# Third pair's weight slices ahead of head 1's copies, the rest of the weights behind them in stages

## The chip, the cores and the metric

The kernel runs on all 8 cores of one Trainium2 chip. Each core works alone on half of the query rows of one of four sequences. TensorE (PE) multiplies, VectorE (DVE), ScalarE (ACT) and GpSimd (POOL) work beside it, and SyncE (SP) issues nearly all transfers (DMAs). The metric is the device time of the slowest core in microseconds (us). "About 2%" is taken for what counts as a difference.

## The reference

One transformer block on x of 4 sequences x 1024 tokens x 128 features: causal attention of 16 heads of width 64, then a gated feed-forward layer.

```python
xn = layernorm(x)
q, k, v = (einsum('bsd,hed->bhse', xn, w) for w in (wq, wk, wv))
scores = where(causal, q @ k.T / sqrt(64), -1e9)
heads = softmax(scores) @ v
x = x + layernorm(concat(heads) @ wo.T)
xn = layernorm(x)
x = x + layernorm((silu(xn @ wg.T) * (xn @ wu.T)) @ wd.T)   # wg, wu, wd from integers / 127
```

## The kernel before

Everything is multiplied in float16 as a high and a low part: a float32 value is rounded to the high part, and the rounding error is kept as the low part. The program is fully unrolled, each engine with its own list in one fixed order, and semaphores between them. Heads are taken in turn (h = 0 to 15), two to a pair (u = 0 to 7). A head's scores come twice: "s" items (max_scores, L660 to L695) give the row maxima, five banks to a head, which DVE reduces (row_max, L1085); "st" items (scores, L697 to L724) give the transposed scores, five slots to a head, which ACT turns into exponentials (exp: p_f at L924, p_hi at L927). "pv" items (values, L726 to L757) multiply them with v. The table ITEMS sets the order on PE and ACT, and POOL follows it.

POOL does two things in the main loop: for each slot the low part p_lo = p_f - p_hi (split, L1317 to L1323), and, at slots that the table POOL_WEIGHTS names, a 128x128 slice of the weights w (0 is wq, 1 is wk, 2 is wv) of pair u in three instructions: scaling (L1311), high part (L1313), low part (L1315). Its order there is: wk of pair 2; slots (0,0) and (0,1); wq of pair 2; slots (0,2) to (0,4); wv of pair 2; slot (1,0); **wv of pair 3**; slot (1,1); wk of pair 3; slots (1,2) to (1,4); wq of pair 3; then the slots of head 2. PE multiplies wv of pairs 2 and 3 together, in the item v(1,0), so v(1,0) waits for both. Pair 3's wv is thus the first of the later slices that anything needs. The item pv(1,1) waits for the low parts of the slots (1,2) and (1,3).

SP's list is one queue: first x and the weights of pairs 0 and 1, then the constant rows of the first two operand buffers (spare(0), spare(1): 384 and 256 KB each, L490 and L493), then three loads with the weights of pairs 2 to 7 (384 KB each, L507), then two copies inside the core's memory that give head 1 duplicates of its keys and queries (L511, L513; 128 KB each), for which the item s(1,2) waits on PE; then, for each pair u from 1, ten copies that stack keys and queries (L537 to L560), and late_loads(u): for u = 1 the constant rows of the third buffer (spare(2)). POOL waits for all three weight loads ahead of wk of pair 2 (L1359 and L1360).

Of the kernel before, what the change touches and what calls it, by code (L numbers as in the profile page):

```python
# [28 lines left out]
P = 128  # L29
# [82 lines left out]
FIRST_WEIGHTS = [1, 0, 2]  # L112
# [111 lines left out]
def build(nc, xk, xo, wq, wk, wv, wo, wg, wu, wd, ident_in, aux_q, aux_k, key_cols, key_ones, out):  # L224
    ctx = ExitStack()

    def sb(name, shape, dt):
        return ctx.enter_context(nc.sbuf_tensor(name, shape, dt))
# [4 lines left out]
    def sem(name):  # L233
        return ctx.enter_context(nc.semaphore(name))

    with ctx:

        x_sb = sb("x_sb", [P, TILES, DIM], F32)
        w_raw = sb("w_raw", [P, 4, PAIRS, P], F32)
# [100 lines left out]
        x_in = [sem("x_in0"), sem("x_in1")]  # L340
        w_first_in = [sem(f"w_first_in{w}") for w in range(3)]
        w_second_in = [sem(f"w_second_in{w}") for w in range(3)]
        w_in = [sem(f"w_in{w}") for w in range(4)]
        xo_in, f_in, const_in, key_in = (sem(n) for n in ("xo_in", "f_in", "const_in", "key_in"))
        spare_in = [sem(f"spare_in{b}") for b in range(K_BUFS)]
# [37 lines left out]
        def misc_at(*task):  # L383
            return MISC.index(task)

        def lo_count(n):

            return LOW_ORDER.index(MISC[n]) + 1
# [88 lines left out]
        @block.sync  # L477
        def _(sp):

            for g in range(2):  # L480
                sp.dma_start(x_sb[:, g * 4:(g + 1) * 4, :].rearrange("p t d -> p (t d)"), xk[:, g * CH:(g + 1) * CH]
                             ).then_inc(x_in[g], 16)
            sp.dma_start(ident[:, :], ident_in).then_inc(const_in, 16)
            for w in FIRST_WEIGHTS[1:]:
                sp.dma_start(w_raw[:, w, 0, :], (wq, wk, wv)[w][:, 0:P]).then_inc(w_first_in[w], 16)

            def spare(b):

                two = slice(2 * b, 2 * b + 2)
                sp.dma_start(qs_all[HEAD:P, two, 1:4, :].rearrange("p n q c -> p n (q c)"),  # L490
                             aux_q.rearrange("p q c -> p (q c)").unsqueeze(1).to_broadcast([HEAD, 2, 3 * ROWS])
                             ).then_inc(spare_in[b], 16)
                sp.dma_start(ks_all[HEAD:P, two, 1, :], aux_k.unsqueeze(1).to_broadcast([HEAD, 2, SEQ])  # L493
                             ).then_inc(spare_in[b], 16)

            def second(w):
                sp.dma_start(w_raw[:, w, 1, :], (wq, wk, wv)[w][:, P:2 * P]).then_inc(w_second_in[w], 16)

            second(1)
            second(0)  # L500
            second(2)
            spare(0)
            sp.dma_start(key_cols_sb[:, :], key_cols).then_inc(key_in, 16)
            sp.dma_start(key_ones_sb[:, :], key_ones).then_inc(key_in, 16)
            spare(1)
            for w in FIRST_WEIGHTS:
                sp.dma_start(w_raw[:, w, 2:, :].rearrange("p u c -> p (u c)"), (wq, wk, wv)[w][:, 2 * P:]  # L507
                             ).then_inc(w_in[w], 16)

            sp.wait_ge(misc_hi, misc_at("kd", 1, 1) + 1)  # L510
            sp.dma_start(ks[0][1][0:HEAD, 1, :], ks[0][1][0:HEAD, 0, :]).then_inc(copied_in, 16)  # L511
            sp.wait_ge(misc_hi, misc_at("qd", 1, 0) + 1)
            sp.dma_start(qs[0][1][0:HEAD, 1:3, :], qs[0][1][0:HEAD, 0, :].unsqueeze(1).to_broadcast([HEAD, 2, ROWS])  # L513
                         ).then_inc(copied_in, 16)

            def late_loads(u):

                if u == 1:
                    spare(2)
                elif u == 2:  # L520
                    sp.dma_start(w_raw[:, 3, :, :].rearrange("p u c -> p (u c)"), wo).then_inc(w_in[3], 16)
                elif u == 3:
                    for f, src in enumerate((wg, wu, wd)):
                        sp.dma_start(f_int[:, f, :], src).then_inc(f_in, 16)
                elif u == 4:
                    sp.dma_start(xo_sb[:, 0:BLOCKS, :].rearrange("p i d -> p (i d)"), xo).then_inc(xo_in, 16)

            for u in range(1, PAIRS):
                b = u % K_BUFS
                if u >= K_BUFS:  # L530
                    sp.wait_ge(st_ready, (2 * (u - K_BUFS) + 2) * NS)

                def rows(h):
                    return slice(h * HEAD, (h + 1) * HEAD)

                def keys_high(h):
                    sp.dma_start(ks[b][h][0:HEAD, :, :], k_hi[rows(h), u % 2, :].unsqueeze(1).to_broadcast([HEAD, 2, SEQ])  # L537
                                 ).then_inc(k_stacked[b][h], 16)

                def keys_low(h):  # L540
                    sp.dma_start(ks[b][h][HEAD:P, 0, :], k_lo[rows(h), u % 2, :]).then_inc(k_stacked[b][h], 16)

                def queries_high(h):
                    q = q_hi[rows(h), u % 2, :]
                    sp.dma_start(qs[b][h][0:HEAD, 0:3, :], q.unsqueeze(1).to_broadcast([HEAD, 3, ROWS])
                                 ).then_inc(q_stacked[b][h], 16)
                    sp.dma_start(qs[b][h][HEAD:P, 0, :], q).then_inc(q_stacked[b][h], 16)

                sp.wait_ge(misc_hi, misc_at("k", u, 1) + 1)
                keys_high(0)  # L550
                sp.wait_ge(misc_lo, lo_count(misc_at("k", u, 1)))
                keys_low(0)
                sp.wait_ge(misc_hi, misc_at("q", u, 0) + 1)
                queries_high(0)
                keys_high(1)
                keys_low(1)
                queries_high(1)
                sp.wait_ge(misc_lo, lo_count(misc_at("q", u, 0)))
                for h in range(2):
                    sp.dma_start(qs[b][h][0:HEAD, 3, :], q_lo[rows(h), u % 2, :]).then_inc(q_lo_stacked[b][h], 16)  # L560
                late_loads(u)

            for m in range(2):
                sp.wait_ge(out_ready, m + 1)
                sp.dma_start(out[:, 2 * m * DIM:(2 * m + 2) * DIM],
                             out_sb[:, 2 * m:2 * m + 2, :].rearrange("p i d -> p (i d)")).then_inc(out_done, 16)
            sp.wait_ge(out_done, 32)
# [308 lines left out]
        def _(act):  # L876
# [25 lines left out]
            def misc(kind, u, half):  # L902
                n = misc_at(kind, u, half)
                act.wait_ge(misc_filled, n + 1)
                if kind == "m":
                    wait_m_dst(act, u)
                    nc.scalar.copy(m_dst(u, slice(P, 3 * P)), misc_bank(n)[HEAD:HEAD + 1, 0:2 * P]
                                   ).then_inc(misc_hi, 1)
                    return
                wait_misc_dst(act, kind, u)  # L910
                (hi, _), scale = misc_dst(kind, u, half)
                nc.scalar.activation(hi, misc_src(n, kind), ACT.Copy, scale=scale).then_inc(misc_hi, 1)  # L912
                if (kind, u, half) in STAGED:
                    rows = slice(HEAD, P) if kind == "kd" else slice(0, HEAD)
                    nc.scalar.activation(stage(kind, u, half)[rows, :], misc_src(n, kind)[rows, :], ACT.Copy,
                                         scale=scale).then_inc(staged, 1)
# [359 lines left out]
        def _(pool):  # L1276
# [30 lines left out]
            def weights(w, u):  # L1307

                n = POOL_ORDER.index((w, u)) + 1
                raw, hi, lo = w_raw[:, w, u, :], w_hi[:, w, u, :], w_lo[:, w, u, :]  # L1310
                gp.tensor_scalar(raw, raw, W_SCALE, 0.0, ALU.mult, ALU.add).then_inc(w_scaled, 1)  # L1311
                pool.wait_ge(w_scaled, len(FIRST_WEIGHTS) + n)
                gp.tensor_copy(hi, raw).then_inc(w_hi_done, 1)  # L1313
                pool.wait_ge(w_hi_done, n)
                gp.tensor_tensor(lo, raw, hi, ALU.subtract).then_inc(w_lo_done, 1)  # L1315
# [24 lines left out]
            def second_weights(w):  # L1340
                pool.wait_ge(w_second_in[w], 16)
                weights(w, 1)
# [13 lines left out]
            gp.tensor_tensor(xv_hi[:, :], xT_hi[:, 0, :], key_cols_sb[:, :], ALU.mult).then_inc(xv_made, 1)  # L1356
            gp.tensor_tensor(xv_lo[:, :], xT_lo[:, 0, :], key_cols_sb[:, :], ALU.mult).then_inc(xv_made, 1)
            gp.tensor_copy(v_ext[:, :, :, 2 * HEAD].rearrange("p b t -> p (b t)"), key_ones_sb[:, :]).then_inc(ones_made, 1)
            for w in FIRST_WEIGHTS:  # L1359
                pool.wait_ge(w_in[w], 16)  # L1360
            weights(1, 2)
            pending = None
            for item in ITEMS:
# [89 lines left out]
```

## Time and profile before

| what | value |
|---|---|
| times of two runs | 161.64 and 164.71 us, median 163.18 us |
| the profiled execution | 159.35 us |
| its span, slowest core (core 3) | 157.6 us |
| spans of all cores | 155.3 to 157.6 us |
| PE, DVE, ACT, POOL busy | 90%, 86%, 78%, 73% of the span |
| granted TensorE clock, mean over the span | 0.986 to 0.993 of full speed |
| DMA in the first six of the page's 40 slices | 5, 7, 9, 9, 9, 5 tenths busy |

The page shows one execution on the slowest core; a number in brackets behind a row of a timeline is the idle time of the engine ahead of that instruction, and what ended it. All starts are counted from the start of the span on that core. Where the word "lands" stands, it is the issue plus the time from issue to landing that the DMA view gives.

### The profile page before, as it was taken

Reading aid. Unit: us, or ns where it says so; the run is one execution under the profiler, and the core shown is the slowest. Engines: PE = TensorE matmul, PEld = TensorE weight load, DVE = VectorE, ACT = ScalarE, POOL = GpSimd, SP = SyncE. Lnnn points to the kernel's source line nnn. Section 1 sums busy time; section 2 is a strip of 40 time slices with the busy share of each in tenths; the row PEclk is TensorE's granted clock in tenths of the full one; section 3 lists DMA queues with packets and bytes.
Section 4 is the critical chain, followed back from the end, with each engine's and each line's share of the span. In section 5 each row is a group of like instructions: output and inputs, shape, how many; then the busy total and the mean of one; then the engine's idle time right before and its main releaser. Section 6 shows DMA issues by size and latency. Waiting matters only on the chain.

```text
span 157.6 us, 5332 instructions; the slowest of 8 cores (155.3 to 157.6 us)
## 1 busy us (share of the span) xinstructions
PE 142.1 (90%) x1971; PEld 104.7 (66%) x1971; DVE 135.2 (86%) x362; ACT 123.2 (78%) x267; POOL 114.9 (73%) x167
## 2 busy tenths in 40 slices
PE   7989758899998999999999989999999999996940
PEld 2343337478867886886788768878877888752720
DVE  2888978998989898989889798979899966979883
ACT  3158769978988989996999799979988999532751
POOL 0568969899969997998799899968777963014162
PEclk9999999999999999999999999999999999999996
DMA  5799957789709751970393069007800000000001
GB/s 130 155 202 189 283 116 176 157 197 211 189 20 209 168 147 39 212 175 18 78 214 83 4 139 210 23 4 160 200 15 4 0 4 0 4 0 0 6 0 67
DMA packets 12426, 16.57 MB, mean 105 GB/s; under 512 B 1712, under 2 KB 7984, under 8 KB 12400
## 3 DMA queue, kind: packets, MB, share of 16 engines
q1 hardware_dynamic: 12256, 16.16, 45.3%
q8 instruction: 16, 0.26, 0.6%
q14 instruction: 10, 0.08, 0.2%
q10 hardware_dynamic: 144, 0.07, 0.1%
HBM read 5.60 MB, written 0.26 MB: 37 GB/s over the span
## 4 chain that ended last, share of the span: by engine, by line
PE 56%; DVE 18%; ACT 9%; issue 6%; DMA 6%; POOL 2%; POOLq 0%; DVEq 0%; ACTq 0%
PE st_ps L719 8%; PE st_ps L721 6%; PE s_ps L691 5%; PE o_ps L755 4%; PE o_ps L751 4%; PE o_ps L752 4%; DMA qs_all<-qs_all 3%; DVE part_max L1085 3%; PE s_ps L693 3%; ACT p_hi L927 3%; DMA x_sb<-xk 2%; PE misc_ps L588 2%; PE misc_ps L591 2%; PE misc_ps L589 2%; DVE bst L997 2%
## 5 line engine op out<-in xcount | busy, mean ns | idle before, releaser
L1322 POOL TENSOR_TENSOR p_lo<-p_f,p_hi 128x448 f16<-128x448 f32 (+1 forms) x73 | 77.1, 1075 | 11.6 <-ACT p_hi L927 11.3
L1085 DVE TENSOR_REDUCE part_max<-s_ps 128x1 f32<-128x512 f32 (+1 forms) x80 | 53.9, 684 | 2.2 <-PE s_ps L693 1.5
L924 ACT ACTIVATE p_f<-st_ps 128x448 f32<-128x448 f32 (+1 forms) x80 | 46.5, 582 | 8.7 <-PE st_ps L722 8.3
L927 ACT ACTIVATE p_hi<-st_ps 128x448 f16<-128x448 f32 (+1 forms) x80 | 46.9, 586 | 0.0
L719 PE MATMUL st_ps<-qs_all,ks_all 128*128 128x512 f16 (+7 forms) x128 | 32.9, 285 | 1.4 <-DVE qs_all L1045 0.7
L752 PE MATMUL o_ps<-v_ext,p_hi 128*128 128x64 f16 x300 | 33.0, 193 | 0.0
L751 PE MATMUL o_ps<-v_ext,p_hi 128*128 128x65 f16 x300 | 32.9, 192 | 0.0
L755 PE MATMUL o_ps<-v_ext,p_lo 128*128 128x65 f16 x300 | 29.9, 194 | 0.0
L721 PE MATMUL st_ps<-qs_all,ks_all 65*128 65x448 f16 (+6 forms) x112 | 29.1, 274 | 0.0
L751 PEld LDWEIGHTS o_ps<-v_ext,p_hi 128*128 128x128 f16 x300 | 27.8, 98 | 1.6
L752 PEld LDWEIGHTS o_ps<-v_ext,p_hi 128*128 128x128 f16 x300 | 26.1, 97 | 2.4
L755 PEld LDWEIGHTS o_ps<-v_ext,p_lo 128*128 128x128 f16 x300 | 24.0, 97 | 0.0
L722 PE MATMUL st_ps<-qs_all,ks_all 128*128 128x64 f16 x128 | 23.5, 193 | 0.0
L691 PE MATMUL s_ps<-ks_all,qs_all 128*128 128x512 f16 (+1 forms) x64 | 20.5, 325 | 2.5 <-DMA qs_all<-qs_all 1.6
L722 PEld LDWEIGHTS st_ps<-qs_all,ks_all 128*128 128x128 f16 x128 | 12.6, 98 | 5.2
L693 PE MATMUL s_ps<-ks_all,qs_all 128*128 128x128 f16 x128 | 14.9, 218 | 0.4 <-DVE part_max L1085 0.4
L719 PEld LDWEIGHTS st_ps<-qs_all,ks_all 128*128 128x128 f16 x128 | 11.9, 97 | 3.9 <-issue 1.4
L1282 POOL TENSOR_TENSOR rstd<-veps,minus_half 128x2 f32<-128x2 f32 (+1 forms) x6 | 4.8, 807 | 12.4 <-DVE veps L1010 11.3
L1062 DVE SCALAR_TENSOR_TENSOR k_lo<-misc_ps,k_hi 128x512 f16<-128x512 f32 x13 | 9.0, 689 | 3.5 <-ACT k_hi L912 3.4
L693 PEld LDWEIGHTS s_ps<-ks_all,qs_all 128*128 128x128 f16 x128 | 10.0, 97 | 2.5 <-DVE part_max L1085 0.7
L721 PEld LDWEIGHTS st_ps<-qs_all,ks_all 65*128 65x128 f16 x112 | 10.8, 97 | 0.9
L1062 DVE SCALAR_TENSOR_TENSOR v_ext<-misc_ps,v_ext 128x512 f16<-128x512 f32 x13 | 8.9, 686 | 2.8 <-ACT v_ext L912 2.8
(220 smaller groups left out, 336.3 us busy)
## 6 DMA issues: line engine op xcount, KB each, us to landing
ks_all<-k_hi SPq DMA_DIRECT2D x14, 256.0 KB, 3.3
qs_all<-q_hi SPq DMA_DIRECT2D x14, 192.0 KB, 3.3
ks_all<-k_lo SPq DMA_DIRECT2D x14, 128.0 KB, 3.1
qs_all<-aux_q SPq DMA_DIRECT2D x3, 384.0 KB, 6.2
qs_all<-q_hi SPq DMA_DIRECT2D x14, 64.0 KB, 2.9
qs_all<-q_lo SPq DMA_DIRECT2D x14, 64.0 KB, 2.3
ks_all<-aux_k SPq DMA_DIRECT2D x3, 256.0 KB, 7.4
x_sb<-xk SPq DMA_DIRECT2D x2, 256.0 KB, 4.1
```

Source lines behind the costliest of these rows:

```text
L691: last = mm(o[:, 0:full * P], q[:, 0, rows], k[:, 0, t0 * P:(t0 + full) * P], start=True, stop=True)
L693: last = mm(o[:, (t - t0) * P:(t - t0 + 1) * P], q[:, 1 + t % 2, rows], k[:, 1, t * P:(t + 1) * P], start=True, stop=True)
L719: mm(o, k[:, 0, key], q[:, 0, q0:ROWS], start=True, stop=False)
L721: mm(o[:, GROUP:], k[0:HEAD + 1, 1, key], q[0:HEAD + 1, 3, q1:ROWS], start=False, stop=False)
L722: last = mm(o[:, 0:GROUP], k[:, 1, key], q[:, 3, q0:q1], start=False, stop=True)
L751: mm(o, chunk(p_hi, t), value(t)[:, HEAD:2 * HEAD + 1], start=start, stop=False)
L752: mm(o[:, 0:HEAD], chunk(p_hi, t), value(t)[:, 0:HEAD], start=False, stop=False)
L755: return mm(o, chunk(p_lo, t), value(t)[:, HEAD:2 * HEAD + 1], start=False, stop=stop)
L924: nc.scalar.activation(p_f[:, j, 0:SLOT_WIDTH[j]], scored, ACT.Exp)
L927: nc.scalar.activation(slot_part(p_hi, h, j), scored, ACT.Exp).then_inc(exp_done, 1)
L1085: nc.vector.tensor_reduce(part_max[:, h % 2, cols], s_ps[:, n % 2, 0:len(parts) * keys].rearrange("p (i k) -> p i k", k=keys), AX_X, ALU.m ...
L1322: gp.tensor_tensor(slot_part(p_lo, h, j), p_f[:, j, 0:SLOT_WIDTH[j]], slot_part(p_hi, h, j), ALU.subtract).then_inc(lo_done["pool"], 1)
```

## The change

The three loads of 384 KB are cut. The slice of pair 2 (64 KB for each of wk, wq, wv) stays where they were, ahead of head 1's copies, and gets semaphores of its own (w_third_in). The slices of pairs 3 to 7 (320 KB each) follow later: wk's right behind the copies, wq's and wv's in late_loads(1), wq's ahead of spare(2) and wv's behind it. POOL's one wait for all three loads becomes a wait in front of each slice for the load that carries it.

```diff
             for w in FIRST_WEIGHTS:
-                sp.dma_start(w_raw[:, w, 2:, :].rearrange("p u c -> p (u c)"), (wq, wk, wv)[w][:, 2 * P:]
+                sp.dma_start(w_raw[:, w, 2, :], (wq, wk, wv)[w][:, 2 * P:3 * P]).then_inc(w_third_in[w], 16)
+
+            def remaining(w):
+                sp.dma_start(w_raw[:, w, 3:, :].rearrange("p u c -> p (u c)"), (wq, wk, wv)[w][:, 3 * P:]
                              ).then_inc(w_in[w], 16)
...
                          ).then_inc(copied_in, 16)
+            remaining(1)
 
             def late_loads(u):
 
                 if u == 1:
+                    remaining(0)
                     spare(2)
+                    remaining(2)
...
                 n = POOL_ORDER.index((w, u)) + 1
+                if u >= 2:
+                    pool.wait_ge(w_third_in[w] if u == 2 else w_in[w], 16)
...
-            for w in FIRST_WEIGHTS:
-                pool.wait_ge(w_in[w], 16)
```

On SP, at the place of head 1's copies (ks_all<-ks_all and qs_all<-qs_all), there stood before:

```order
L507 DMA w_raw<-wk 128x768
L507 DMA w_raw<-wq 128x768
L507 DMA w_raw<-wv 128x768
L511 DMA ks_all<-ks_all 64x1024 [waits misc_hi]
L513 DMA qs_all<-qs_all 64x2x512 [waits misc_hi]
L537 DMA ks_all<-k_hi 64x2x1024 [waits misc_hi]
```

and now, with wk's remaining 640 columns between the copies and the first stacking copy:

```order
L508 DMA w_raw<-wk 128x128
L508 DMA w_raw<-wq 128x128
L508 DMA w_raw<-wv 128x128
L515 DMA ks_all<-ks_all 64x1024 [waits misc_hi]
L517 DMA qs_all<-qs_all 64x2x512 [waits misc_hi]
L511 DMA w_raw<-wk 128x640
L544 DMA ks_all<-k_hi 64x2x1024 [waits misc_hi]
```

Of the three loads each keeps 128 of its 768 columns ahead of the copies. On SP at the end of pair 1's stacking copies, where late_loads(1) stands, it now reads:

```order
L567 DMA qs_all<-q_lo 64x512 [waits misc_lo]
L567 DMA qs_all<-q_lo 64x512
L511 DMA w_raw<-wq 128x640
L491 DMA qs_all<-aux_q 64x2x1536
L494 DMA ks_all<-aux_k 64x2x1024
L511 DMA w_raw<-wv 128x640
L544 DMA ks_all<-k_hi 64x2x1024 [waits misc_hi]
```

The two L511 rows are new there; aux_q and aux_k (spare(2)) and the first stacking copy of pair 2 stood alone before. On POOL, from wv of pair 2 on, the program now reads (w_third_in2 is wv's slice of pair 2, w_in2 the load of wv's remaining slices):

```order
L1320 TENSOR_SCALAR w_raw<-w_raw 128x128 [waits w_third_in2]
L1322 CAST w_hi<-w_raw 128x128 [waits w_scaled]
L1324 TENSOR_TENSOR w_lo<-w_raw,w_hi 128x128 [waits w_hi_done]
L1331 TENSOR_TENSOR p_lo<-p_f,p_hi 128x512 [waits exp_done]
L1320 TENSOR_SCALAR w_raw<-w_raw 128x128 [waits w_in2]
L1322 CAST w_hi<-w_raw 128x128 [waits w_scaled]
L1324 TENSOR_TENSOR w_lo<-w_raw,w_hi 128x128 [waits w_hi_done]
L1331 TENSOR_TENSOR p_lo<-p_f,p_hi 128x448 [waits exp_done]
L1320 TENSOR_SCALAR w_raw<-w_raw 128x128 [waits w_in1]
```

The instructions and their order are as before; the first L1320 rows carried no wait for a load then, since all of it was waited for once, ahead of pair 2.

## Rows read from the trace of the kernel before

**Rows 1.** Cores view: span and mean granted clock.

```profile
core 3: 157.6 us, clock 0.992
core 4: 156.6 us, clock 0.992
core 5: 157.5 us, clock 0.993
...
core 7: 156.1 us, clock 0.987
```

**Rows 2.** Chain of waits, core 3: start us, us, what.

```profile
16.75 5.47 DMA qs_all<-qs_all
```

**Rows 3.** Timeline of PE, core 3: start us, us, instruction, idle before.

```profile
20.62 0.19 PE L722 MATMUL st_ps<-qs_all,ks_all 128*128 128x64 f16 x1
22.46 0.27 PE L691 MATMUL s_ps<-ks_all,qs_all 128*128 128x256 f16 x1 [1.65 <-DMA qs_all<-qs_all]
```

**Rows 4.** Timeline of POOL, core 3.

```profile
21.53 0.30 POOL L1311 TENSOR_SCALAR w_raw<-w_raw 128x128 f32<-128x128 f32 x1 [1.19 <-DMA w_raw<-wv]
```

**Rows 5.** Timeline of SP, core 3: its issues.

```profile
8.27 0.58 SPq L507 DMA_DIRECT2D w_raw<-wk  x1
8.89 0.61 SPq L507 DMA_DIRECT2D w_raw<-wq  x1
...
16.75 0.62 SPq L513 DMA_DIRECT2D qs_all<-qs_all  x1
18.52 0.59 SPq L537 DMA_DIRECT2D ks_all<-k_hi  x1
```

**Rows 6.** DMA view, core 3: count, KB of one, us from issue to landing.

```profile
w_raw<-wo SPq DMA_DIRECT2D x1, 512.0 KB, 4.0
w_raw<-wk SPq DMA_DIRECT2D x1, 384.0 KB, 9.4
w_raw<-wq SPq DMA_DIRECT2D x1, 384.0 KB, 9.9
w_raw<-wv SPq DMA_DIRECT2D x1, 384.0 KB, 11.8
xn<-xo SPq DMA_DIRECT2D x1, 256.0 KB, 2.8
```

**Rows 7.** DMA view, core 2, 16.8 to 17.4 us.

```profile
qs_all<-qs_all SPq DMA_DIRECT2D x1, 128.0 KB, 2.4
```

**Rows 8.** Timeline of SP, core 7: spare(2), and the last copy for head 4.

```profile
27.97 0.65 SPq L490 DMA_DIRECT2D qs_all<-aux_q  x1
28.66 0.64 SPq L493 DMA_DIRECT2D ks_all<-aux_k  x1
...
33.44 0.59 SPq L547 DMA_DIRECT2D qs_all<-q_hi  x1
```

**Rows 9.** DMA view, core 7, around spare(2), then around 33.4 us.

```profile
qs_all<-aux_q SPq DMA_DIRECT2D x1, 384.0 KB, 4.7
ks_all<-aux_k SPq DMA_DIRECT2D x1, 256.0 KB, 5.2
...
qs_all<-q_hi SPq DMA_DIRECT2D x1, 64.0 KB, 4.0
```

**Rows 10.** Timeline of POOL, core 7: wv of pair 3, then slots.

```profile
30.18 0.30 POOL L1311 TENSOR_SCALAR w_raw<-w_raw 128x128 f32<-128x128 f32 x1
...
30.91 0.43 POOL L1315 TENSOR_TENSOR w_lo<-w_raw,w_hi 128x128 f16<-128x128 f32 x1
...
33.42 3.02 POOL L1322 TENSOR_TENSOR p_lo<-p_f,p_hi 128x448 f16<-128x448 f32 x3
```

**Rows 11.** Timeline of PE, core 7: v(1,0), s(4,0), pv(1,1).

```profile
35.90 0.27 PE L581 MATMUL misc_ps<-w_hi,xv_hi 128*128 128x256 f16 x1
...
38.39 0.38 PE L691 MATMUL s_ps<-ks_all,qs_all 128*128 128x512 f16 x1
38.61 0.19 PE L751 MATMUL o_ps<-v_ext,p_hi 128*128 128x65 f16 x1
```

More of the change, by code:

```diff
@@ L342, in build @@
         w_second_in = [sem(f"w_second_in{w}") for w in range(3)]
+        w_third_in = [sem(f"w_third_in{w}") for w in range(3)]
         w_in = [sem(f"w_in{w}") for w in range(4)]
```

## The prediction
> **What bounds the kernel now.** I read the cores first [rows 1]: core 3 ends at 157.6 us and core 5 at 157.5, the next is core 4 at 156.6, core 7 is at 156.1, all at nearly the same granted clock. So the time is set by something that cores 3 and 5 have and the others lack. The chain of waits of core 3 shows it as its longest single piece: the second of head 1's copies, 5.47 us from 16.75 to 22.22 [rows 2]. In the timeline PE has started its last matmul before it at 20.62 and then stands for 1.65 us, up to 22.46 [rows 3]. On core 2 the same copy lands 2.4 us after its issue [rows 7]. Core 5 has the same wait; on the other six cores PE doesn't wait there. What lies ahead of the copy in SP's queue is 1152 KB of weights, issued from 8.27 us on [rows 5], which land only 9.4, 9.9 and 11.8 us after their issues [rows 6]. After this place PE, ACT, DVE and POOL are all nearly full, and a delay of PE stays: core 3 lost 1.65 us and ends 1.5 us after core 7, 0.91 of it. Core 7 is therefore my picture of core 3 without the wait, and the rows below are its rows.
>
> **The gain.** Of 1152 KB, 960 KB leave the queue ahead of the copies. The landings of wk's and wq's loads (8.27 + 9.4 = 17.67 and 8.89 + 9.9 = 18.79, [rows 5, 6]) stand 1.12 us apart, so 384 KB cost 1.12 us of queue and 960 KB 2.8. The copy would land at 22.22 - 2.8 = 19.4 us, and at 16.75 + 2.4 = 19.15 at the earliest. PE wants it at 22.46 - 1.65 = 20.81 [rows 3], so the wait is gone with 1.4 us to spare. Cores 3 and 5 gain the 1.5 us by which they trail core 7; the slowest core then is core 4, and the time of the kernel falls by 157.6 - 156.6 = 1.0 us. That is the most that this part can give; its other end is nothing, if the copies are still late.
>
> **Edits that cost nothing.** POOL's wait of 1.19 us for the old loads [rows 4] goes on core 3, but POOL next needs exponentials that come later by the same PE wait, so I count it inside the gain. The slice of wk of pair 2 is used at 21.53 us on core 3 [rows 4]; the three slices are 192 KB, 0.56 us of queue by the rate above, in place of the 1152 KB that have landed by then, so they are early. wk's remaining load is issued behind the second copy, at 16.75 + 0.62 = 17.37 us, and takes SP about 0.6 us, while SP's next issue comes at 18.52, since it waits for ScalarE [rows 5]: hidden. If that cover were gone, each added issue would cost the stacking copies 0.6 us. wq's load leaves before wv's and is used after it: hidden too.
>
> **The price: wv's remaining load.** POOL needs it at 30.18 us on core 7 [rows 10], before anything else from these loads. Before the change POOL had it by 21.53 us on core 3 [rows 4]; now it is issued behind wq's load and both rows of spare(2). SP comes to that place at 27.97 [rows 8]; then come wq (0.61 by the row of its old load, [rows 5]), the two constant loads (0.65 and 0.64) and three gaps of 0.04, so wv is issued at 29.99 us, 0.2 us before POOL wants it landed. When does it land?
> - From below: as if nothing were ahead of it. Loads of 256 and 512 KB took 2.8 and 4.0 us [rows 6], so 320 KB about 3.2, and it lands at 33.2.
> - From above: as wk's and wv's loads did in the crowded start, 9.4 to 11.8 us [rows 6], and it lands at 39.4 to 41.8.
> - What I take: the second constant load lands at 28.66 + 5.2 = 33.86 [rows 8, 9]. Two loads of 320 KB, one ahead of it and one behind, add 2 x 1.12 x 320/384 = 1.87 us. It lands at **35.73**, 5.7 us after its issue. This is nearest to the rows of the same place and queue.
>
> In the Trainium skill, the page "DMA: Bandwidth & Descriptors", section "Anatomy of one DMA", gives a DMA about 2.0 us plus its bytes at 436 GB/s, which for 320 KB is an estimate of 2.75 us, and landing at 32.7; in the same page's "Rules for kernel authors" stands to issue a DMA early and wait on its semaphore late, which speaks against this place in the queue. Loads of 256 KB (2.8 us) agree with the fit, and those issued behind others (9.4 to 11.8 us) do not.
>
> So POOL stands for 35.73 - 30.18 = 5.55 us. Behind the waiting instruction are the three of this slice, the slot (1,1), wk of pair 3 and the slots (1,2) to (1,4), back to back in the rows. POOL isn't on the chain, and what counts is who waits for it. The low part of the slot (1,3) ends at 33.42 + 2/3 x 3.02 = 35.43 [rows 10]; pv(1,1) wants it at 38.61 [rows 11]: 3.18 us of slack. The low part of wv of pair 3 ends at 30.91 + 0.43 = 31.34 and v(1,0) wants it at 35.90: 4.56 us of slack. The smallest slack decides: PE loses 5.55 - 3.18 = 2.37 us, of which 0.99 is already spent at v(1,0). With the 0.91 from above that leaves 2.16 us at the end. It falls on every core, since it hangs on SP's order alone.
>
> A second transfer becomes late by the same queue: the last copy for head 4 landed at 33.44 + 4.0 = 37.44 [rows 8, 9], and s(4,0) wants it at 38.39 [rows 11]. With 1.87 us more ahead of it, it is 0.9 us late; PE has already lost 0.99 us at v(1,0) when it comes to s(4,0), so it adds nothing.
>
> **The sum.** 157.6 - 1.0 + 2.16 = 158.8 us of span on the slowest core, 1.2 us more than now. The profiled execution took 159.35 us beside its span of 157.6, so it becomes 160.55. Of the executions shown, 164.71 lies 3.4% above that one and is left out; the other two, 159.35 and 161.64, have the mean 160.5, to which 1.2 is added: **161.7 us**. The median of the two timed runs, 163.18, lies 2.8 us above this base.
>
> **Rivals.**
> - *wv's load lands at once.* If the queue has room, it lands at 33.2 us, POOL stands 3.0 us, under the slack of 3.18, and only the gain is left: 160.5 - 1.0 = 159.5. For it: the span of core 7 has room before spare(2), whose loads need only 4.7 and 5.2 us. Against it: two constant loads of 640 KB directly ahead. By the fit of the Trainium skill's page "DMA: Bandwidth & Descriptors" named above POOL would stand 2.5 us, and this rival would hold. Chance 0.20.
> - *It lands late, and the kernel is slower.* The whole chip reads these loads at once, as at the start. With 9.4 to 11.8 us POOL stands 9.2 to 11.6 us, PE loses 6.0 to 8.4, of which 0.91 stay: 5.5 to 7.7, less the gain of 1.0, so 165.0 to 167.2. It decides for "slower" from 3.2 us on, that is from a landing at 38.0 us on core 7 (8.0 us after the issue). For it: each of the three old loads took longer than that. Against it: they stood behind 640 KB of constants and beside the rest of the first loads. Chance 0.17.
> - *The change doesn't take the copy wait away.* The copies are held by something else than the weights, and cores 3 and 5 keep their 1.65 us. Then the price falls on top, less what these cores have in hand: about 0.8 to 1.0 us worse than my forecast, 162.6. Against it: the two loads just ahead land in the same microseconds as the copies. Chance 0.08.
>
> My forecast has 0.55. Its own range, with the landing of wv's load moved by 1 us either way, is 160.7 to 162.7. The range for 8 in 10 starts at the first rival counted from the profiled execution, 159.35 - 1.0 = 158.4, and reaches up into the late landing, 165.0. About 2% (3.2 us) is what a measurement of this kernel can tell from no change. Faster by more would take over three times the gain that the slowest core has: 0.05. Slower: the second rival, 0.17. Within: 0.78.
>
> **What would show it.** In the changed kernel's trace PE has no wait for a copy near 21 us on any core, and the cores that were slowest join the others. POOL shows one idle stretch near 30 us, ended by the load of wv, of 4.5 to 6.5 us; PE shows waits for POOL near 36 us (v(1,0), for the weights) and near 39 us (pv(1,1), for p_lo), 2 to 2.5 us together. If POOL's stretch is under 3.2 us, the first rival holds; over 7.8 us, the second. If the stretch is there and PE doesn't wait, my slack is wrong; if PE waits and the spans don't grow, the 0.91 is.

## The result and the profile after

The changed kernel takes 165.09 us (median of 11 runs, 163.8 to 166.04), the kernel before 161.55 us (median of 10); the ratio is 1.0242, with a 95% interval of 1.0187 to 1.0298. The kernel is slower by 3.5 us; that it is slower is clear, that it is slower by over 2% isn't from this interval alone. The forecast was 161.7 us with a range up to 165.0, and 0.17 for "slower". Ratios here and below are over undisturbed runs, so they differ a little from those of the medians. In the three later sets the kernel before had medians of 158.95, 160.0 and 161.45 us, so each version below is compared by its ratio to the kernel before of its own set. The profiled execution of the changed kernel took 165.71 us with a span of 163.9.

The cores view of the changed kernel (span, mean granted clock), which answers to [rows 1]:

```profile
core 0: 158.6 us, clock 0.986
core 1: 163.5 us, clock 0.966
...
core 3: 163.6 us, clock 0.981
...
core 7: 163.9 us, clock 0.971
```

Core 7, which was the picture of an undisturbed core at 156.1 us, is now the slowest, and the clock of cores 1 and 7 is lower than any was before. SP's timeline of core 7 and, below it, the DMA view (KB of one, us from issue to landing) of the same core show why; they answer to [rows 8, 9]:

```profile
28.16 0.57 SPq L511 DMA_DIRECT2D w_raw<-wq  x1
28.77 0.65 SPq L491 DMA_DIRECT2D qs_all<-aux_q  x1
29.46 0.64 SPq L494 DMA_DIRECT2D ks_all<-aux_k  x1
30.14 0.58 SPq L511 DMA_DIRECT2D w_raw<-wv  x1
30.95 0.62 SPq L544 DMA_DIRECT2D ks_all<-k_hi  x1
```

```profile
qs_all<-aux_q SPq DMA_DIRECT2D x1, 384.0 KB, 7.2
w_raw<-wq SPq DMA_DIRECT2D x1, 320.0 KB, 7.1
w_raw<-wv SPq DMA_DIRECT2D x1, 320.0 KB, 10.5
ks_all<-aux_k SPq DMA_DIRECT2D x1, 256.0 KB, 9.7
ks_all<-k_hi SPq DMA_DIRECT2D x1, 256.0 KB, 9.0
```

wv's load is issued at 30.14 us, as forecast (29.99), but lands 10.5 us later and not 5.7. Everything issued around it is late as well: the constants, which took 4.7 and 5.2 us before, take 7.2 and 9.7, and the first stacking copy of pair 2 takes 9.0. POOL's and PE's timelines of core 7 give the two waits, and the chain of waits has the load as its largest piece:

```profile
40.75 0.30 POOL L1320 TENSOR_SCALAR w_raw<-w_raw 128x128 f32<-128x128 f32 x1 [10.61 <-DMA w_raw<-wv]
```

```profile
42.06 0.37 PE L588 MATMUL misc_ps<-w_hi,xv_hi 128*128 128x256 f16 x1 [6.07 <-POOL w_lo L1324]
```

```profile
30.14 10.53 DMA w_raw<-wv
```

From the same views of every core:

| core | wv's load lands after, us | POOL stands, us | less 4.56 | PE stands at v(1,0), us | span before, us | span after, us |
|---|---|---|---|---|---|---|
| 0 | 6.1 | 5.99 | 1.43 | 1.46 | 156.1 | 158.6 |
| 1 | 8.9 | 8.70 | 4.14 | 4.17 | 155.3 | 163.5 |
| 2 | 7.4 | 7.34 | 2.78 | 2.80 | 156.2 | 160.3 |
| 3 | 9.7 | 9.57 | 5.01 | 5.02 | 157.6 | 163.6 |
| 4 | 7.0 | 7.39 | 2.83 | 2.85 | 156.6 | 161.3 |
| 5 | 7.0 | 6.90 | 2.34 | 2.35 | 157.5 | 159.7 |
| 6 | 8.2 | 8.22 | 3.66 | 3.68 | 156.5 | 161.3 |
| 7 | 10.5 | 10.61 | 6.05 | 6.07 | 156.1 | 163.9 |

PE's wait is POOL's stretch less the slack of 4.56 us of the prediction, on all eight cores within 0.03 us. On core 0 PE waits a second time, at pv(1,1), for 1.21 us:

```profile
36.70 0.27 PE L588 MATMUL misc_ps<-w_hi,xv_hi 128*128 128x256 f16 x1 [1.46 <-POOL w_lo L1324]
40.81 0.19 PE L758 MATMUL o_ps<-v_ext,p_hi 128*128 128x65 f16 x1 [1.21 <-POOL p_lo L1331]
```

Together that is 2.67 us, where POOL's stretch less 3.18 is 2.81. So the places and the slacks are right, and what is wrong is the length of the load. Two more things go beyond the forecast. The windows view of core 7 (stretch, length, busy us of PE, PEld, DVE, ACT and POOL with counts, granted clock, DMA share, GB/s) shows them:

```profile
30.00:32.00 2.00, 2.00 (x24) 1.27 (x23) 2.00 (x5) 1.56 (x3) 0.14 (x1) 1.00 0.71 125
32.00:34.00 2.00, 2.00 (x46) 1.83 (x45) 2.00 (x7) 1.70 (x4) 0.00 (x0) 1.00 0.68 155
34.00:36.00 2.00, 1.88 (x36) 1.38 (x34) 1.90 (x5) 1.41 (x4) 0.00 (x0) 1.00 1.04 209
36.00:38.00 2.00, 0.00 (x0) 0.00 (x0) 0.90 (x3) 0.89 (x2) 0.00 (x0) 1.00 1.06 151
38.00:40.00 2.00, 0.00 (x0) 0.00 (x0) 0.00 (x0) 0.00 (x0) 0.00 (x0) 0.60 1.09 221
40.00:42.00 2.00, 0.00 (x0) 0.00 (x0) 0.00 (x0) 0.00 (x0) 1.10 (x4) 0.50 1.03 217
42.00:44.00 2.00, 1.94 (x9) 1.18 (x10) 0.00 (x0) 0.47 (x1) 1.85 (x5) 0.50 1.10 260
44.00:46.00 2.00, 2.00 (x21) 1.63 (x20) 1.66 (x5) 1.41 (x4) 2.00 (x4) 0.69 0.88 208
```

From 34 to 44 us the DMA engines are full by this view (1.03 to 1.10), and they move 151 to 260 GB/s. In the kernel before, core 3 moved more when the first of the old weight loads landed:

```profile
16.00:18.00 2.00, 1.87 (x13) 0.89 (x13) 1.96 (x6) 1.75 (x5) 1.93 (x3) 1.00 0.98 349
```

After PE has stood from 36 us on, its granted clock on core 7 falls to 0.50 (the lower level, 1.2 GHz) and is still there when the work begins again at 42 us.

The gain, on the other hand, came as forecast: the second of head 1's copies lands 2.3 to 2.7 us after its issue on all eight cores (5.5 before on core 3, [rows 2]), and no PE waits for it.

### The profile page after: what moved, and what is told of

It reads as the page before. It is cut to its first block, busy times and chain, and to the rows that moved or that the text cites. A ratio compares the mean times of both kernels' runs of the same rounds, so it can differ in the third digit from the quotient of the medians.

```text
span 163.9 us, 5334 instructions; the slowest of 8 cores (158.6 to 163.9 us)
## 1 busy us (share of the span) xinstructions
PE 143.2 (87%) x1971; PEld 105.5 (64%) x1971; DVE 135.2 (82%) x362; ACT 123.7 (75%) x267; POOL 114.5 (70%) x167
## 4 chain that ended last, share of the span: by engine, by line
PE 50%; DVE 15%; ACT 14%; DMA 9%; issue 6%; POOL 2%; SPq 2%; POOLq 0%; DVEq 0%; ACTq 0%
PE st_ps L726 7%; DMA w_raw<-wv 6%; PE st_ps L728 5%; ACT p_hi L934 5%; PE s_ps L698 4%; PE o_ps L762 4%; PE o_ps L758 4%; PE o_ps L759 4%; ACT p_f L931 4%; PE s_ps L700 3%; DVE part_max L1092 2%; DMA x_sb<-xk 2%; DVE bst L1004 2%; PE misc_ps L595 2%; PE misc_ps L596 2%
## 5 line engine op out<-in xcount | busy, mean ns | idle before, releaser
L1320 POOL TENSOR_SCALAR w_raw<-w_raw 128x128 f32<-128x128 f32 x21 | 6.9, 327 | 10.6 <-DMA w_raw<-wv 10.6
L919 ACT ACTIVATE v_ext<-misc_ps 128x512 f16<-128x512 f32 x13 | 8.2, 633 | 7.1 <-PE misc_ps L590 7.1
```

## Experiments

**wv's load right behind the copies.** The first theory was that POOL's wait for wv's load is the whole loss.

```diff
+            remaining(2)
             remaining(1)
...
                     spare(2)
-                    remaining(2)
```

> The staged order, but wv's remaining load (320 KB) goes right behind head 1's copies, ahead of wk's, and only wq's stays in front of spare(2). Theory A (the whole loss is POOL's wait for wv's remaining load): POOL's wait near 30 us is gone, no core has the copy wait of 1.65 us, and the kernel gains the 1.0 us that the slowest cores had in hand: about 160.5 us, 1.0 us under the kernel before. Rival B (the loss comes from having the stacking copies of pairs 1 and 2 behind weights): 640 KB now stand ahead of pair 1's copies, 1.9 us of queue, PE waits for them at head 2's first scores by 1 to 2 us, and the time stays above 162 us.

Measured: 163.17 us against 158.95 of the kernel before in the same set, ratio 1.0274 (1.0194 to 1.0354). POOL's wait is gone on every core, and the loss isn't. PE's timeline of core 7, the slowest, has a new wait in its place, at s(4,0), for pair 2's stacking copies:

```profile
41.66 0.58 PE L698 MATMUL s_ps<-ks_all,qs_all 128*128 128x512 f16 x1 [3.07 <-DMA qs_all<-q_hi]
```

PE waits up to 1.35 us for pair 1's copies at s(2,0) too (0.62 to 1.35 us on five cores). Theory A falls: there is a second price. Rival B has it in part: its waits at head 2's first scores are there and the time stays above 162 us, but the longer waits are those of pair 2's copies.

**wv's load first in late_loads(1).**

```diff
                 if u == 1:
+                    remaining(2)
                     remaining(0)
                     spare(2)
-                    remaining(2)
```

> In late_loads(1) wv's remaining load goes first, then wq's, then spare(2). It is issued near 28.2 us in place of 30.1. Theory A1 (own queue: what stands ahead of it on the same core sets the landing): it lands about 3.2 us after the issue on every core, POOL stands 1.2 us, under PE's slack of 3.18, and the time is about 160.5 us. Rival A2 (all eight cores read their weights at the same moment, and that sets it): it lands as wq's load did there, 3.3 to 7.1 us after the issue by core, POOL stands up to 5.1 us on the worst core, PE loses up to 1.9, and the time is 161.5 to 162.5 us.

Measured: ratio 1.0365 (1.0317 to 1.0414). The load lands 3.5 to 5.3 us after its issue, POOL stands 1.45 to 3.76 us, and PE has no wait for POOL over 0.5 us. The landing differs by core, as A2 has it, and isn't 3.2 us on every core, as A1 has it. Neither forecast of the time held, since both counted POOL alone: PE stands 1.39 to 4.37 us at s(4,0), on core 2:

```profile
42.80 0.59 PE L698 MATMUL s_ps<-ks_all,qs_all 128*128 128x512 f16 x1 [4.37 <-DMA qs_all<-q_hi]
```

**Pair 3's slices alone.** In late_loads(1) wq and wv bring 64 KB each; pairs 4 to 7 follow in late_loads(2).

```diff
...
+            def fourth(w):
+                sp.dma_start(w_raw[:, w, 3, :], (wq, wk, wv)[w][:, 3 * P:4 * P]).then_inc(w_fourth_in[w], 16)
...
-                    remaining(0)
+                    fourth(0)
                     spare(2)
-                    remaining(2)
+                    fourth(2)
                 elif u == 2:
+                    remaining(0, 4)
+                    remaining(2, 4)
...
```

> In late_loads(1) wq and wv load pair 3's slice alone (64 KB each in place of 320), the rest goes in late_loads(2), ahead of wo. Theory A1 (own queue): 512 KB less ahead of and in wv's load are 1.5 us, so it lands 4.5 to 9 us after the issue, by core, PE loses 1.5 us less: about 163.5 us. Rival A2 (eight cores reading at once): with 40% of the bytes of that moment gone the spread between cores goes too, it lands as spare(2) did before the change (5.2 to 5.6 us) plus 0.4, POOL stands 4.5 to 5 us, and the time is 161.5 to 162 us.

Measured: 161.52 us, ratio 1.0186 (1.0136 to 1.0237). wv's slice lands 4.3 to 5.5 us after its issue, so the spread over the cores falls from 4.4 to 1.2 us. That the time in us is A2's is luck: the kernel before took 158.95 us in this set, and 1.86% over it is more than either forecast, which 161.5 to 163.5 us beside 161.55 put at 0 to 1.2%. POOL stands 4.15 to 6.09 us, where A2 has 4.5 to 5. Whether the neighbours' reads are the reason is for the next run to say. The slacks hold again; on core 2 POOL stands 5.59 us and PE 1.06 + 1.24 us, where 5.59 - 3.18 = 2.41.

**One core alone.**

```diff
+RUN_CORES = 1
...
-    res = run_bass_kernel_spmd(nc, maps, core_ids=list(range(CORES)))
+    res = run_bass_kernel_spmd(nc, maps[:RUN_CORES], core_ids=list(range(RUN_CORES)))
...
```

> The changed kernel on core 0 alone; the rest of the output repeats what that core computes, so only the trace is of use. Theory A1 (own queue): wv's remaining load still lands 5.7 us after its issue, POOL stands about 5.5 us. Rival A2 (the other cores' reads set how long it takes): it lands in about 4 us, as wq's load in about 3, and the spread of 6.1 to 10.5 us between the cores is the work of the neighbours.

Measured, in one execution; POOL's timeline and the DMA view of the only core:

```profile
37.21 0.30 POOL L1321 TENSOR_SCALAR w_raw<-w_raw 128x128 f32<-128x128 f32 x1 [7.42 <-DMA w_raw<-wv]
```

```profile
qs_all<-aux_q SPq DMA_DIRECT2D x1, 384.0 KB, 5.3
w_raw<-wq SPq DMA_DIRECT2D x1, 320.0 KB, 4.0
w_raw<-wv SPq DMA_DIRECT2D x1, 320.0 KB, 7.5
ks_all<-aux_k SPq DMA_DIRECT2D x1, 256.0 KB, 6.6
ks_all<-k_hi SPq DMA_DIRECT2D x1, 256.0 KB, 6.7
```

Both miss: 7.5 us, with no other core at work, is within the 6.1 to 10.5 of the eight and far over 4. The core's own transfers are enough to make the load late; neighbours aren't needed. And what stands ahead of it, which gave 5.7, isn't all of it. A1 leaves out the traffic issued behind it, which the next run holds back.

**Pair 2's stacking copies held back.**

```diff
+                if u == 2:
+                    sp.wait_ge(w_in[2], 16)
                 sp.wait_ge(misc_hi, misc_at("k", u, 1) + 1)
                 keys_high(0)
```

> The changed kernel, but SP holds pair 2's stacking copies back until wv's remaining load has landed. Theory F (transfers issued behind a load share the DMA engines with it and slow it): wv's load lands 1.5 to 3 us sooner, 4.5 to 7.5 us after its issue on the eight cores in place of 6.1 to 10.5, POOL stands that much less; the copies then come late and PE waits for them at head 4's first scores. Rival G (only what is ahead in the queue counts): it lands as before, 6.1 to 10.5 us.

Measured, in one execution: wv's load lands 6.0 to 7.1 us after its issue on the eight cores, 6.6 in the mean. Of the changed kernel there are two profiled executions: 6.1 to 10.5, and 6.8 to 9.2 in the repetition below, both 8.1 in the mean. POOL stands 5.87 to 7.92 us. On core 0, the DMA view with nothing issued behind wv's load until it is there:

```profile
qs_all<-aux_q SPq DMA_DIRECT2D x1, 384.0 KB, 5.5
w_raw<-wq SPq DMA_DIRECT2D x1, 320.0 KB, 4.7
w_raw<-wv SPq DMA_DIRECT2D x1, 320.0 KB, 6.2
ks_all<-aux_k SPq DMA_DIRECT2D x1, 256.0 KB, 6.1
```

Theory F holds in direction: the slow landings are gone, while the fastest hardly move. Then PE waits for the held copies at s(4,0), by 1.05 to 1.13 us on four cores; all in all this execution took 163.53 us. A load is thus slowed by stacking copies issued behind it. The hold acted on all eight cores at once, so a core's own copies and its neighbours' aren't told apart here; but the core alone, with its own copies behind the load, needed 7.5 us, more than any of the eight under the hold. The Trainium skill, page "DMA: Bandwidth & Descriptors", section "Queues, rings and completion order", says that each engine takes its descriptors in ring order, but that completion isn't first in, first out for an issuing engine. The trace of the changed kernel agrees with the second half: on core 7 pair 2's first stacking copy, issued at 30.95 us behind wv's load, landed at 30.95 + 9.0 = 39.95, and the load, issued at 30.14, at 40.67. If ring order alone set the landing, the hold should have changed nothing.

**wv of pair 3 in front, all else as changed.**

```diff
-                sp.dma_start(w_raw[:, w, 2, :], (wq, wk, wv)[w][:, 2 * P:3 * P]).then_inc(w_third_in[w], 16)
+                to = 4 if w == 2 else 3
+                sp.dma_start(w_raw[:, w, 2:to, :].rearrange("p u c -> p (u c)"), (wq, wk, wv)[w][:, 2 * P:to * P]
+                             ).then_inc(w_third_in[w], 16)
...
```

> The changed kernel, but wv's slice of pair 3 (64 KB) goes with its slice of pair 2 ahead of head 1's copies, so POOL waits for no late load at wv of pair 3; the transfers between 28 and 40 us are the same but for those 64 KB. Theory H (a second price lies hidden behind POOL's wait): PE now waits at head 4's first scores for the stacking copies of pair 2, 2 to 4.5 us by core, and the kernel stays 1.5 to 2.5% over the kernel before. Rival I (POOL's wait is the whole price, as the prediction had it): PE has no wait over 1 us there and the kernel is at 0.99 to 1.00 of the kernel before.

Measured: 163.34 us, ratio 1.0275 (1.0183 to 1.0367). No POOL waits for a load, and PE stands 1.23 to 5.04 us at s(4,0), on core 6:

```profile
44.11 0.59 PE L701 MATMUL s_ps<-ks_all,qs_all 128*128 128x512 f16 x1 [5.04 <-DMA qs_all<-q_hi]
```

Theory H holds. Behind POOL's wait lies a second price nearly as large as the first. In the changed kernel they overlap, since PE comes to s(4,0) late anyway: no core waits there.

**Keeping PE busy while it waits.** Run twice, the second time beside the changed kernel itself.

```diff
+                    if (kind, u, half) == ("v", 1, 0):
+                        for _ in range(20):
+                            mm(bank, zeros[:, 0:P], zeros[:, :], start=True, stop=True)
```

> The changed kernel with 20 matmuls of zeros (512 columns, 4.3 us at the full clock) into v(1,0)'s own bank ahead of PE's wait for wv's weights. Theory C (the half clock after PE's long idle stretch is part of the loss): the granted clock stays at 1.0 near 40 to 46 us on the slow cores, PE's wait is ended by POOL at the same time as before, and the slowest cores gain 1.2 to 1.7 us: about 163.6 us. Rival D (PE isn't what limits while POOL catches up): the clock stays up and the time stays at 165 us.

> The changed kernel unaltered, beside the others of this set, so that they share one run of the kernel before. Expected: 2 to 4% over the kernel before, with POOL's wait for wv's remaining load of 6 to 10 us by core and PE's wait at v(1,0) equal to it less 4.56 us wherever that is positive.

> The changed kernel with the 20 matmuls of zeros again, now beside the changed kernel itself. Theory C (half clock after the idle stretch is part of the loss): 0.8 to 1.7 us under after_again. Rival D (it costs nothing, PE isn't what limits while POOL catches up): equal to after_again within 0.4 us.

Measured: first 164.27 us (ratio 1.0352, 1.0312 to 1.0392), with the kernel before at 158.95 in that set, so the comparison with the changed kernel needs the second set. There the changed kernel took 165.58 us (1.038, 1.0279 to 1.0481), and with the matmuls 164.47 (1.032, 1.0234 to 1.0406): 1.1 us less, though the intervals overlap. POOL stood 6.70 to 9.21 us in this repetition of the changed kernel, and PE's wait at v(1,0) is again that less 4.56 us. Core 3 had nearly the same POOL stretch in both, 9.21 us and with the matmuls 9.43. Its windows, first of the changed kernel (span 164.3 us), then with the matmuls (span 163.0):

```profile
40.00:42.00 2.00, 0.73 (x4) 0.56 (x5) 0.00 (x0) 0.00 (x0) 1.85 (x4) 0.59 1.10 245
42.00:44.00 2.00, 2.00 (x12) 1.27 (x11) 0.62 (x2) 1.10 (x3) 1.85 (x5) 0.50 1.10 254
44.00:46.00 2.00, 2.00 (x18) 1.48 (x17) 1.21 (x6) 1.07 (x3) 2.00 (x3) 0.50 0.92 220
```

```profile
40.00:42.00 2.00, 1.43 (x11) 0.81 (x10) 0.00 (x0) 0.05 (x1) 1.85 (x5) 1.00 1.08 244
42.00:44.00 2.00, 2.00 (x25) 1.52 (x23) 1.42 (x4) 1.92 (x4) 1.85 (x4) 1.00 1.12 256
44.00:46.00 2.00, 0.85 (x19) 0.72 (x19) 1.44 (x4) 0.98 (x2) 2.00 (x3) 1.00 0.81 195
```

With the clock at 1.00, 25 matmuls instead of 12 start between 42 and 44 us, none of them of zeros. PE then comes to pv(1,1) early enough to wait there, 1.15 us on this core, so part of what the clock gives back is lost to POOL again. Theory C holds for the clock. Its price, 1.1 us by the times and 1.3 us by the spans of core 3, isn't clear of noise.

**Pairs 2 and 3 in front, the rest after pair 2's stacking copies.** This takes the bytes away from 28 to 40 us altogether. It was run twice.

```diff
-                sp.dma_start(w_raw[:, w, 2, :], (wq, wk, wv)[w][:, 2 * P:3 * P]).then_inc(w_third_in[w], 16)
+                sp.dma_start(w_raw[:, w, 2:4, :].rearrange("p u c -> p (u c)"), (wq, wk, wv)[w][:, 2 * P:4 * P]
+                             ).then_inc(w_third_in[w], 16)
...
-            remaining(1)
...
-                    remaining(0)
                     spare(2)
-                    remaining(2)
                 elif u == 2:
+                    remaining(1)
...
+                    remaining(0)
+                    remaining(2)
...
```

> Ahead of head 1's copies stand the slices of pairs 2 and 3 (128 KB for each of wk, wq, wv, 384 KB in place of 1152), and nothing of the weights is loaded between the copies and the end of pair 2's stacking copies: the rest (256 KB each) goes in late_loads(2) around wo. Theory A+B (the loss is the bytes put between 28 and 40 us, met first by POOL at wv and, where that is early, by PE at head 4's first scores): both waits are gone, the copies land near 20 us, before PE wants them at 20.8, and the slowest cores gain what they had in hand: 0.5 to 1.0 us under the kernel before, ratio 0.994 to 1.000. Rival E (wherever the weights go, something behind them is late): PE, POOL or ScalarE waits at pair 4's slices or at wo near 46 to 56 us, and the ratio is over 1.01.

> Pairs 2 and 3 in front and the rest in late_loads(2) once more, for its profile and its interval: 0.990 to 0.999 of the kernel before, no wait of PE for a copy near 21 us, none of POOL for a load of weights, none of PE at head 4's first scores.

Measured: 158.36 us, ratio 0.9948 (0.9912 to 0.9984), and again 158.24 us, ratio 0.9942 (0.9901 to 0.9982). It beats both kernels. In the second profile the second of head 1's copies lands 2.3 to 2.6 us after its issue, and neither POOL nor PE waits for a transfer between 18 and 60 us. The cores view:

```profile
core 4: 155.1 us, clock 0.987
core 5: 156.5 us, clock 0.988
```

These are its shortest and longest spans. The six runs of this version in the second set lie between 158.04 and 158.58 us; the fastest of the kernel before in the two sets took 158.42 and 158.27. So its fastest runs were nearly as fast, and the new version gains by spreading less. That the kernel before loses its time to late copies in the other runs is not shown, as only one of its executions has a profile.

One of the eighteen runs of this version took 163.52 us, and it is the first profiled one. On core 1 (span 161.7 us) there is a late load again, that of wo, which late_loads(2) issues between the remaining weights: it lands 10.4 us after its issue, where the second profile has 5.3 to 7.3. ScalarE waits for it, VectorE for ScalarE, and PE for VectorE:

```profile
w_raw<-wo SPq DMA_DIRECT2D x1, 512.0 KB, 10.4
49.95 0.42 ACT L901 ACTIVATE w_hi<-w_raw 128x256 f16<-128x256 f32 x1 [2.98 <-DMA w_raw<-wo]
52.13 0.58 PE L726 MATMUL st_ps<-qs_all,ks_all 128*128 128x512 f16 x1 [3.13 <-DVE qs_all L1052]
```

This is the place of rival E. So the bytes can be late where they stand now as well, in this one run.

## Why the prediction was wrong

- *The gain.* Right: the copy lands 2.3 to 2.7 us after its issue and cores 3 and 5 lose their wait. The version with both pairs in front agrees in size: 0.5 to 0.6%, where 1.0 us of 161.55 is 0.6%.
- *The edits at no cost.* Right for the third slices and for wk's load; POOL has no other wait for a load.
- *The price: when does wv's load land?* This step failed. Taken was 5.7 us after the issue, with 2 x 1.12 x 320/384 = 1.87 us for the two loads that are new there; measured were 6.1 to 10.5 us. The runs show two things that the term lacks. The transfers issued behind share the DMA engines: with pair 2's copies held back it lands in 6.0 to 7.1 us on eight cores. And the rate was that of another spot. 384 KB in 1.12 us are 351 GB/s, and core 3 of the kernel before did move 349 where the load of wk landed and those of wq and wv were on their way. From 30 to 40 us core 7 of the changed kernel moved 125 to 221, and with the copies held back 185 to 217 from 30 to 36 us. At 198, the mean of the last, the two loads add 3.3 us and not 1.87, and the load lands 7.2 us after its issue. That is an estimate; core 7 with the copies held back measured 7.1. How the rest, up to 10.5 us, divides between a core's own copies and its neighbours stays open. "It falls on every core" was wrong too: PE stands 1.46 to 6.07 us by core. The time is that of the slowest of eight cores, so the longest of eight landings counts and not the usual one: by the table half the cores landed within 7.4 us. The rows for it were there: 9.4 to 11.8 us [rows 6] for loads in a full queue, which the prediction took as an upper bound.
- *The slacks.* Right: 4.56 us to 0.03 on eight cores. The 3.18 us hold to 0.2 on core 0 and with pair 3's slices alone on all eight; on core 5 it is 3.29 us of waits for a forecast of 3.72. On the other six cores of the changed kernel PE doesn't wait at pv(1,1), as at the lower clock it comes there later.
- *The second late transfer, "it adds nothing".* True in the changed kernel, where POOL's wait covers it, but its size was missed: 0.9 us was forecast, 1.2 to 5.0 came when the cover was gone (wv of pair 3 in front).
- *The 0.91 that stays.* Too low. POOL's stretch less 3.18 us, the forecast's loss of PE, is 2.81 us on core 0 and 7.43 on core 7, and their spans grew by 2.5 and 7.8; on cores 2, 4 and 6 the two agree within 0.5 us, so nearly all of it stays. On core 1 the span grew by 8.2 where this gives 5.52. Its granted clock is 0.50 in all three windows from 40 to 46 us, with PE at work from 40.66 us, which is longer than on core 7; how much of the difference that makes is open.
- *The chances.* The second rival (late, and slower) came, at 0.17, with its sign (POOL stands over 7.8 us) on four cores; the time, 165.09 us, is at the lower end of its 165.0 to 167.2. Its reason, eight cores that read at once, isn't needed for 7.5 us, by the run on one core; how much neighbours add to the spread stays open.
- *The Trainium skill's fit*, 2.0 us plus the bytes at 436 GB/s ("DMA: Bandwidth & Descriptors", "Anatomy of one DMA"), is given there for transfers that GpSimd issues; these are issued by SyncE. It would have had 2.75 us for this load, an estimate; the trace disagrees at 6.1 to 10.5. Of the loads in [rows 6], 256 KB took 2.8 us (the fit: 2.6) and 512 KB 4.0 (3.2).
- *The Trainium skill's rule* in the same page's "Rules for kernel authors", to issue early and wait late, agrees for the load itself: with wv issued earlier POOL's wait is shorter or gone. The time didn't follow, at ratios of 1.0274 and 1.0365, since the stacking copies were late instead.

## What to carry to other kernels

A transfer that is moved to clear one spot lands in another: look at what it now stands in front of and who is issued behind it, price it by rows of a queue as full as that spot will be, the rate included, and take the slowest core. Split a load by when its pieces are needed; here the first piece of the part sent later (wv of pair 3) was needed 0.2 us after the issue that was forecast. After a wait is gone, compute the next one on the same engine before you call the gain yours.

## What the runs showed of the hardware

Transfers issued later slow an earlier load: the same 320 KB took 6.0 to 7.1 us with SyncE's queue held behind them on all cores, and up to 10.5 without. With the DMA engines full, core 7 of the changed kernel moved 151 to 260 GB/s from 34 to 44 us, core 3 of the kernel before 349 from 16 to 18 us.

On the six cores of the changed kernel where PE stood 2.80 to 6.07 us at v(1,0), its granted clock fell from 1.00 to about 0.50, and it was still there in full work (core 7 from 42 to 44 us, core 1 from 42 to 46). On cores 0 and 5, where PE stood 1.46 and 2.35 us, it stayed at 1.00, and with matmuls of zeros in the gap it stayed at 1.00 on core 3, too.
